# Toeplitz tiles loaded in three bands of rows, their corners cleared once

## The chip, the cores and the metric

The kernel runs on one core of a Trainium2 chip. The core has TensorE (PE in the profile, with its weight loads as PEld), VectorE (DVE), ScalarE (ACT), GpSimd (POOL) and SyncE (SP), and 16 DMA engines that move data between HBM and the on-chip memory (SBUF). A DMA is issued by an instruction on SP's, ACT's or POOL's queue; its completion raises a semaphore by 16. The metric is the device time of one execution in microseconds. The kernel before takes 1203.58 us, the median of three runs (1203.11 to 1207.49).

## The reference

The reference is one layer of a vision model on 64 images of 3 x 224 x 224. Each image is cut into 196 patches; the real part of each patch's Fourier transform is projected to 192 channels, and a class token and position embeddings are added, which gives 197 tokens of 192 channels. Then

```python
h = tok(x)
h = h + attn(layernorm(h))     # a causal convolution along the tokens, one filter per channel
h = h + ffn(layernorm(h))      # a shared expert and the best two of eight routed experts
```

The change touches the second line only. Its filter K of 197 taps per channel comes from a state space model (64 complex states a channel), and the reference convolves by Fourier transforms of twice the length:

```python
K = einsum('dn,dnl->dl', coef, exp(dA[:, :, None] * ell))
y = ifft(fft(u, 2 * L) * fft(K, 2 * L))[..., :L].real   # y[l] = sum over s <= l of K[l - s] u[s]
```

## The kernel before

The kernel has three stages, each a block of instruction streams, one per engine; a stage begins when all engines have finished the one before.

**embed** (lines 197 to 738) works on 16 groups of four images: SP loads pixels into slots in `area` and `spare`, PE projects, ACT and DVE evict, DVE and POOL compute the layer norm (DVE mean and variance, POOL the reciprocal root, semaphore `nb_ready`), and ACT and DVE write the normalized tokens to `u` (98 tokens by two halves on partitions). Beside that the 210 filter taps of each channel are computed. SP writes them to HBM (`taps`), with 98 zeros behind them, reads them back, and, after POOL has interleaved the channels by twos, writes `tap_pairs` (L299). At the end of embed SP issues the loads of the first six Toeplitz tiles, DVE waits for `nb_ready` and normalizes the last four pieces (L732), then waits for the first tap of each channel (`k<-taps`) and computes the class token's own part `yc` (L737), which ACT stores (L429).

**mix** (lines 748 to 841) does the convolution as matrix products. The 192 channels go in 24 groups of 8. A group's Toeplitz tile holds, for each channel, 98 rows r and 196 columns t with the value K[195 - r - t], which is zero from t = 196 - r on; one more row serves the class token. Since consecutive rows are the same taps shifted by one, the load is a DMA with overlapping source rows. For each channel PE multiplies `u` (stationary, 64 images) with the tile read backwards (L807 and L811), ACT evicts the first half of a group's channels (L831, semaphore `y0`), DVE the second (L841, `y1`). PE may use a PSUM bank for group n only when the evictions of group n - 2 are done.

Ten tiles are held: six in `area` (`NEARLY`), four of their own (`toeplitz`). Groups 0 to 5 and then 6 to 11 use the six, groups 12 to 23 the four in turn. SP's order is a fixed one: groups 0 to 2 at the end of embed, then the second half of `tap_pairs`, then (once PE has read the last pixels) groups 3 to 5; in mix groups 12 to 15 at once, then 6 to 11, each once the group that used its tile before is done (semaphore `conv1`, raised by PE), then 16 to 23 likewise, then two pieces of weights for the next stage. After group 11 ACT stores the first 16 images of the first half (L745, two DMAs of 16 rows), after group 23 pieces of the second half, of 3 and of 13 images.

**feed_forward** does the rest. It begins with loads of what mix has stored.

Each tile is loaded by two DMAs of `load_toeplitz` (L188): L191 moves 98 rows, in each of them four runs (one per pair of channels) of 2 x 196 numbers, 1568 B; L193 moves the single row, four runs. Both raise the tile's semaphore by 16, so PE waits for 32 per use. The loads of before that matter for the count of packets: at the start (L281) `freq`, `pw`, `fa` and `fx` on SP, 72 rows of one run each; 18 pixel loads (L162) and two of `xe` (L273), 128 rows of one run each; two stores of zeros (L291), 96 rows of one run each. On ACT (L339 to L344): `ssm`, `signs`, `ident` of 128 rows, `cls` of 3, `add` and `pos` of 98, one run in each row.

Of the kernel before, what the change touches and what calls it, by code (L numbers as in the profile page):

```python
# [23 lines left out]
HALF = NPATCH // 2  # L24
# [12 lines left out]
GI = 4  # L37
NG = B // GI
# [13 lines left out]
TC = NPATCH  # L52
DQ = DH // 2
SKIP = KL - SEQ
RW = SKIP + 1 + HALF + TC
AREA = max(12 * GT, NPATCH * DQ)
NEARLY = AREA // (CG * TC)
# [123 lines left out]
def toeplitz_slots(area):  # L181

    size = CG * TC
    return [area[0:HALF + 1, i * size:(i + 1) * size].rearrange("p (q c t w) -> p q c t w", q=2, c=CG // 4, w=2)
            for i in [*range(NEARLY // 2, NEARLY), *range(NEARLY // 2)]]


def load_toeplitz(queue, pairs, tile, n, landed):  # L188

    at, step = n * CG * RW, (2 * RW, CG // 2)  # L190
    queue.dma_start(tile[0:HALF].rearrange("p q c t w -> p (q c) (t w)"),  # L191
                    bass.AP(pairs.tensor, at + 2 * (SKIP + 1), [(2, HALF), step, (1, 2 * TC)])).then_inc(landed, 16)
    queue.dma_start(tile[HALF:HALF + 1].rearrange("p q c t w -> p (q c) (t w)"),  # L193
                    bass.AP(pairs.tensor, at + 2 * SKIP, [(RW * D, 1), step, (1, 2 * TC)])).then_inc(landed, 16)


def embed(nc, io, u, area, taps, pairs, resid, mixed, consts, early_in, row_out, yc, spare, weights):

    with ExitStack() as ctx:
        def sb(name, shape, dt=F32):  # L200
# [42 lines left out]
        at = 2 * NSLOT * GT - AREA  # L243
# [283 lines left out]
        def _(dve):  # L527
# [193 lines left out]
            for at in range(NG + 2):  # L721
# [5 lines left out]
                if 0 <= at - 2:  # L727
                    finish(at - 2)
            g = NG - 1
            dve.wait_ge(s["nb_ready"], NG)  # L730
            for n in range(GI, 2 * GI):
                last = nc.vector.tensor_scalar(u[0:HALF, n % 2, GI * g + n // 2], h[g % NH][:, n // 2, n % 2],  # L732
# [12 lines left out]
        queue.dma_start(rows, y[q * B + first:q * B + last].rearrange("p l d -> p (l d)")).then_inc(done, 16)  # L745


def mix(nc, u, area, y_stored, pairs, mixed, early_in, row_out, spare, block_stored, io, weights):

    with ExitStack() as ctx:  # L750
        def sb(name, shape, dt=F32):
            return ctx.enter_context(nc.sbuf_tensor(name, shape, dt))

        def sem(name):
            return ctx.enter_context(nc.semaphore(name))

        CQ = CG // 2
        HG = NCG // 2
        NTAP = 4
        t = [sb(f"toeplitz{i}", [HALF + 1, 2, CQ // 2, TC, 2]) for i in range(NTAP)]  # L760
        early = toeplitz_slots(area)
        y = [x[:, 0:NPATCH * DQ].rearrange("p (l d) -> p l d", l=NPATCH) for x in (spare, area)]
        ps = ctx.enter_context(nc.psum_tensor("conv", [128, 4, 512], F32))
        t_in = [sem(f"t_in{i}") for i in range(NTAP)]
        conv0, conv1, y0, y1 = (sem(n) for n in ("conv0", "conv1", "y0", "y1"))
        block = ctx.enter_context(nc.Block())

        def channel(n, q, c):
            return n // HG * DH + q * DQ + n % HG * CQ + c

        @block.sync
        def _(sp):
            def load(n):
                if n < HG:
                    load_toeplitz(sp, pairs, early[n % NEARLY], n, early_in[n % NEARLY])
                else:
                    load_toeplitz(sp, pairs, t[n % NTAP], n, t_in[n % NTAP])

            for n in range(HG, HG + NTAP):
                load(n)  # L780
            for n in range(NEARLY, HG):
                sp.wait_ge(conv1, n - NEARLY + 1)
                load(n)
            for n in range(HG + NTAP, NCG):
                sp.wait_ge(conv1, n - NTAP + 1)
                load(n)
            for n in range(2):
                load_weights(sp, io, weights, n)
            sp.wait_ge(row_out, 16 * 4)

        @block.tensor
        def _(pe):
            for n in range(NCG):
                if n < HG:
                    tile = early[n % NEARLY]
                    pe.wait_ge(early_in[n % NEARLY], 32 * (n // NEARLY + 1))
                else:
                    tile = t[n % NTAP]
                    pe.wait_ge(t_in[n % NTAP], 32 * ((n - HG) // NTAP + 1))
                for bank, (done, used) in enumerate(((conv0, y0), (conv1, y1))):  # L800
                    if n >= 2:
                        pe.wait_ge(used, n - 1)
                    for c in range(2 * bank, 2 * bank + 2):
                        col = (c % 2) * TC
                        for q in range(2):
                            o = ps[q * B:(q + 1) * B, 2 * (n % 2) + bank, col:col + TC]
                            nc.tensor.matmul(o, u[0:HALF + 1, 0, :, channel(n, q, c)], tile[:, q, c // 2, ::-1, c % 2],  # L807
                                             start=True, stop=False)
                        for q in range(2):
                            o = ps[q * B:(q + 1) * B, 2 * (n % 2) + bank, col + HALF:col + TC]  # L810
                            last = nc.tensor.matmul(o, u[0:HALF, 1, :, channel(n, q, c)],  # L811
                                                    tile[0:HALF, q, c // 2, ::-1, c % 2][:, 0:HALF],
                                                    start=False, stop=True)
                    last.then_inc(done, 1)

        def out_view(n, bank):
            at = n % HG * CQ + 2 * bank
            return y[n // HG][:, :, at:at + 2].rearrange("p l c -> p c l")

        def sums(n, bank):  # L820
            return ps[:, 2 * (n % 2) + bank, 0:2 * TC].rearrange("p (c l) -> p c l", c=2)

        @block.scalar
        def _(act):
            for n in range(NCG):
                if n == HG:
                    act.wait_ge(y0, HG)
                    act.wait_ge(y1, HG)
                    store_mixed(act, y[0], mixed, 0, block_stored, 0, FIRST_IMAGES)
                act.wait_ge(conv0, n + 1)  # L830
                nc.scalar.mul(out_view(n, 0), sums(n, 0), 1.0 / SCALE).then_inc(y0, 1)  # L831
            act.wait_ge(y0, NCG)
            act.wait_ge(y1, NCG)
            store_mixed(act, y[1], mixed, 1, block_stored, 0, BLOCK_IMAGES)
            store_mixed(act, y[1], mixed, 1, y_stored, BLOCK_IMAGES, FIRST_IMAGES)

        @block.vector
        def _(dve):
            for n in range(NCG):
                dve.wait_ge(conv1, n + 1)  # L840
                nc.vector.tensor_scalar(out_view(n, 1), sums(n, 1), 1.0 / SCALE, None, ALU.mult).then_inc(y1, 1)  # L841


# [1185 lines left out]
def build(nc, io, out):  # L2029
    taps = nc.dram_tensor("taps", (D, RW), F32, kind="Internal").ap()  # L2030
    pairs = nc.dram_tensor("tap_pairs", (D // 2, RW, 2), F32, kind="Internal").ap()
    resid = nc.dram_tensor("resid", (NTOK, D), F32, kind="Internal").ap()
    mixed = nc.dram_tensor("mixed", (4, NTOK, DQ), F32, kind="Internal").ap()
    routed = nc.dram_tensor("routed", (XROWS, RX // 2), U32, kind="Internal").ap()
    parts = nc.dram_tensor("parts", (2 * NTOK, D), F32, kind="Internal").ap()
    with ExitStack() as outer:
        y_stored = outer.enter_context(nc.semaphore("y_stored"))

        area = outer.enter_context(nc.sbuf_tensor("area", [128, AREA], F32))
        spare = outer.enter_context(nc.sbuf_tensor("spare", [128, NPATCH * DQ], F32))  # L2040
        consts = load_constants(nc, io, outer)
        weights = {"stage": [outer.enter_context(nc.sbuf_tensor(f"stage{i}", [128, W_EXPERT], F32)) for i in range(2)],
                   "in": [outer.enter_context(nc.semaphore(f"stage_in{i}")) for i in range(2)]}
        block_stored = outer.enter_context(nc.semaphore("block_stored"))
        row_out = outer.enter_context(nc.semaphore("row_out"))
        early_in = [outer.enter_context(nc.semaphore(f"early_in{i}")) for i in range(NEARLY)]
        with ExitStack() as ctx:

            u = ctx.enter_context(nc.sbuf_tensor("u", [128, 2, B, D], F32))
            yc = ctx.enter_context(nc.sbuf_tensor("yc", [1, D], F32))  # L2050
            embed(nc, io, u, area, taps, pairs, resid, mixed, consts, early_in, row_out, yc, spare, weights)
            mix(nc, u, area, y_stored, pairs, mixed, early_in, row_out, spare, block_stored, io, weights)
        feed_forward(nc, io, spare, area, block_stored, y_stored, weights, resid, mixed, routed, parts, out, consts)


# [109 lines left out]
```

## Time and profile before

| | |
|---|---|
| median of three runs | 1203.58 us |
| the profiled execution | 1206.15 us, span 1204.3 us |
| PE busy | 1064.2 us (88%) |
| DVE busy | 900.5 us (75%) |
| POOL busy | 666.6 us (55%) |
| ACT busy | 563.3 us (47%) |
| DMA, SP's queue (q1) | 145.31 MB, 43.3% of 16 engines' span |
| DMA, ACT's queue (q10) | 12.93 MB, 4.1% |
| embed | 0 to 227.3 us |
| mix | 227.3 to 310.1 us, its last matmul ends at 303.6 |
| feed forward | 310.1 us to the end |

The page gives busy time by engine, then the span in 40 slices of 30.1 us with a digit for the busy tenths of each engine, the clock that TensorE was granted (1.0 is 2.4 GHz, 0.5 is 1.2 GHz) and the share of DMA. Further views cut the trace: a table by stages, a table of who waited for whom, the instructions in order of time, and the DMA queues in a stretch, with the number of packets, their MB and the time that they took as a share of 16 engines. A line such as L191 is a line of the kernel. In a timeline row the numbers ahead are the start and the length in us, and a bracket at the end gives the idle time before it and what ended it.

### The profile page before, as it was taken

The numbers are of one execution on the slowest core, as the hardware profiler recorded it, in microseconds if no ns is written. First come the engines' busy times: TensorE is split into PE (matmuls) and PEld (weight loads), VectorE is DVE, ScalarE is ACT, GpSimd is POOL, SyncE is SP. The second block draws the span as 40 slices with busy tenths as digits, with TensorE's granted clock in tenths as the row PEclk, the third lists the DMA queues.
The fourth block names the chain that finished last, engine by engine and source line by source line (L and its number), as shares of the span: only waits on it lengthen the run. The fifth ranks groups of instructions, "written<-read, shape, count | busy, mean of one in ns | idle before, by whom it ended". The sixth has DMA issues, their size and how long they took to land. (4 is left out here: it accounts for less than half of the span.)

```text
span 1204.3 us, 25710 instructions
## 1 busy us (share of the span) xinstructions
PE 1064.2 (88%) x8503; PEld 757.0 (63%) x8504; DVE 900.5 (75%) x2723; ACT 563.3 (47%) x1076; POOL 666.6 (55%) x682
## 2 busy tenths in 40 slices
PE   5978999487189998999799899699999999989997
PEld 5867889486156665565566566466666666656665
DVE  6999866222358878888778787578888888885898
ACT  1243533222255465556455454256666656553332
POOL 0124422000138777877778776148778788775453
PEclk9989899788689999999999999899999999999999
DMA  8687686979888434544333221734444444435997
GB/s 310 222 273 229 224 279 163 243 146 218 189 184 203 137 81 120 143 110 123 94 104 101 81 64 51 218 100 131 137 136 143 131 133 143 138 110 160 310 297 231
DMA packets 204100, 199.01 MB, mean 165 GB/s; under 512 B 69832, under 2 KB 182730, under 8 KB 203718
## 3 DMA queue, kind: packets, MB, share of 16 engines
q1 hardware_dynamic: 169280, 145.31, 43.3%
q0 software_dynamic: 19488, 39.17, 9.5%
q10 hardware_dynamic: 15206, 12.93, 4.1%
q8 instruction: 71, 1.16, 0.4%
q14 instruction: 55, 0.45, 0.1%
HBM read 123.82 MB, written 74.65 MB: 165 GB/s over the span
## 5 line engine op out<-in xcount | busy, mean ns | idle before, releaser
L1760 POOL DMA_INDIRECT parts<-unit_yu,unit_token x208 | 224.8, 1081 | 60.9 <-issue 59.1
L1325 POOL DMA_INDIRECT routed<-rows_w,slot x198 | 218.0, 1101 | 63.9 <-issue 63.8
L1177 PE MATMUL pso<-ffn_w_hi,hh 128*128 128x192 f16 x456 | 113.5, 249 | 31.0 <-DVE hl L1507 23.5
L1502 DVE SCALAR_TENSOR_TENSOR hf<-psu,sg 128x512 f32<-128x512 f32 x114 | 78.7, 691 | 82.5 <-PE psu L1162 48.5
L442 POOL TENSOR_TENSOR e_rs<-e_ve,mhalf 98x8 f32<-98x8 f32 x16 | 49.6, 3099 | 139.3 <-DVE e_ve L680 131.1
L1249 ACT ACTIVATE sg<-psg 128x512 f32<-128x512 f32 x114 | 68.1, 598 | 107.2 <-PE psg L1162 107.1
L1162 PE MATMUL psg<-xt,ffn_w_hi 128*128 128x512 f16 x342 | 115.0, 391 | 0.0
L1177 PE MATMUL pso<-ffn_w_hi,hl 128*128 128x192 f16 x456 | 113.7, 249 | 0.0
L1177 PE MATMUL pso<-ffn_w_lo,hh 128*128 128x192 f16 x456 | 113.5, 249 | 0.0
L1162 PE MATMUL psu<-xt,ffn_w_hi 128*128 128x512 f16 x342 | 111.9, 382 | 0.0
L390 ACT ACTIVATE u<-spare,e_nb,e_rs 98x192 f32<-98x192 f32 x124 | 56.2, 535 | 94.0 <-POOL e_nb L444 78.8
L512 PE MATMUL ps<-w,area 128*98 128x192 f32 x528 | 99.1, 331 | 0.0
L1507 DVE TENSOR_TENSOR hl<-hf,hh 128x512 f16<-128x512 f32 x114 | 89.3, 783 | 0.3 <-ACT hh L1255 0.3
L1162 PE MATMUL psg<-xt,ffn_w_lo 128*128 128x512 f16 x228 | 89.1, 391 | 0.0
L1725 ACT ACTIVATE unit_yu<-u_out,unit_gates 128x192 f32<-128x192 f32 x104 | 38.1, 418 | 107.1 <-DVE unit_gates L1802 103.3
L1162 PE MATMUL psu<-xt,ffn_w_lo 128*128 128x512 f16 x228 | 86.9, 381 | 0.0
L512 PEld LDWEIGHTS ps<-w,area 128*98 128x98 f32 x528 | 82.1, 167 | 4.9
L1974 POOL TENSOR_TENSOR end_part<-end_part 128x768 f32<-128x768 f32 (+1 forms) x25 | 49.0, 1959 | 51.3 <-DMA end_part<-parts 51.3
L1177 PEld LDWEIGHTS pso<-ffn_w_hi,hh 128*128 128x128 f16 x456 | 44.9, 99 | 46.6 <-DVE hl L1507 33.0
L1255 ACT CAST hh<-hf 128x512 f16<-128x512 f32 x114 | 70.0, 614 | 7.7 <-DVE hf L1502 6.7
L1162 PEld LDWEIGHTS psu<-xt,ffn_w_hi 128*128 128x128 f16 x342 | 33.8, 99 | 41.3 <-issue 1.6
L1827 DVE SCALAR_TENSOR_TENSOR unit_h<-u_up,stage 128x512 f32<-128x512 f32 x52 | 36.0, 692 | 29.4 <-ACT stage L1733 23.9
(248 smaller groups left out, 3038.4 us busy)
## 6 DMA issues: line engine op xcount, KB each, us to landing
unit_xu<-routed SPq DMA_DIRECT2D x53, 392.0 KB
end_part<-parts SPq DMA_DIRECT2D x48, 384.0 KB, 5.2
area<-in_xa_dram SPq DMA_DIRECT2D x33, 392.0 KB, 5.4
area<-in_xb_dram SPq DMA_DIRECT2D x33, 392.0 KB, 7.0
resid<-spare ACTq DMA_DIRECT2D x32, 294.0 KB
hin<-resid SPq DMA_DIRECT2D x24, 384.0 KB
yin<-mixed SPq DMA_DIRECT2D x96, 96.0 KB
area<-tap_pairs SPq DMA_DIRECT2D x12, 600.2 KB
```

Of the source, the lines that this page charges most:

```text
L390: last = nc.scalar.activation(u[0:HALF, n % 2, GI * g + n // 2], h[g % NH][:, n // 2, n % 2], ACT.Identity, bias=nb[g % NH][:, n], scale=r ...
L442: nc.gpsimd.tensor_tensor(rs[i][:], ve[i][:], mhalf[:], ALU.pow).then_inc(s["rs_ready"], 1)
L512: nc.tensor.matmul(out, xa[(C * g + c) % NSLOT][:, t], w32[:, c], start=(plain and c == 0 and k == 0), stop=False, skip_group_check=True)
L1162: last = nc.tensor.matmul(ps[:, m % 2], wt[:, k, cols], xt[b % XR][:, x], start=(a == 0), stop=(a == 4))
L1177: last = nc.tensor.matmul(o, hx[m % 2][:, ts], wd[k][:, m], start=(a == 0 and m == 0 and t % 2 == 0), stop=(a == 2 and m == NSH - 1), skip ...
L1249: nc.scalar.activation(sg[c % 2][:], psg[:, c % 2], ACT.Silu, scale=1.0 / SCALE).then_inc(s["sg_ready"], 1)
L1255: nc.scalar.copy(hh[c % 2][:], hf[c % 2][:]).then_inc(s["hh_ready"], 1)
L1325: nc.gpsimd.indirect_dma_start(out=routed[:, :], out_offset=bass.IndirectOffsetOnAxis(ap=slot[q][:, k, t:t + 1], axis=0), in_=rows_w[q][:, ...
L1502: nc.vector.scalar_tensor_tensor(out=hf[i][:], in0=psu[:, i], scalar=1.0 / SCALE, in1=sg[i][:], op0=ALU.mult, op1=ALU.mult).then_inc(s["hf ...
L1507: nc.vector.tensor_tensor(hl[c % 2][:], hf[c % 2][:], hh[c % 2][:], ALU.subtract).then_inc(s["hl_ready"], 1)
L1760: nc.gpsimd.indirect_dma_start(out=parts[:, :], out_offset=bass.IndirectOffsetOnAxis(ap=token[q][:, k:k + 1], axis=0), in_=y[q][:, k, :], ...
L1974: nc.gpsimd.tensor_tensor(y[i][:, 0, 0:nt], y[i][:, 0, 0:nt], y[i][:, 1, 0:nt], ALU.add).then_inc(pair_added, 1)
```

## The change

The load of the 98 rows becomes three loads, of rows 0 to 31, 32 to 63 and 64 to 97, and each takes only the columns that hold a number other than zero in its first row: 196, 164 and 132 (runs of 1568, 1312 and 1056 B). The load of the single row stays. The columns that are no longer loaded, the corners, are written with zeros by DVE once for each of the ten tiles, by two memsets per tile; later loads of the same tile leave them alone. The six tiles in `area` are cleared at the end of embed, after PE has read the last pixels and before DVE waits for `nb_ready`; the four others in mix, before DVE's first eviction. A semaphore `corners` counts the memsets, and PE waits on it at the first use of each tile. The tile's semaphore now reaches 64 per use.

```diff
+BANDS = ((0, 32, TC), (32, 64, TC - 32), (64, HALF, TC - 64))
+BAND_DMAS = len(BANDS) + 1
+
+def clear_corners(nc, tile, done):
+
+    for first, last, width in BANDS[1:]:
+        nc.vector.memset(tile[first:last, :, :, width:TC], 0.0).then_inc(done, 1)
+
 def load_toeplitz(queue, pairs, tile, n, landed):
 
     at, step = n * CG * RW, (2 * RW, CG // 2)
-    queue.dma_start(tile[0:HALF].rearrange("p q c t w -> p (q c) (t w)"),
-                    bass.AP(pairs.tensor, at + 2 * (SKIP + 1), [(2, HALF), step, (1, 2 * TC)])).then_inc(landed, 16)
+    for first, last, width in BANDS:
+        queue.dma_start(tile[first:last, :, :, 0:width].rearrange("p q c t w -> p (q c) (t w)"),
+                        bass.AP(pairs.tensor, at + 2 * (SKIP + 1 + first),
+                                [(2, last - first), step, (1, 2 * width)])).then_inc(landed, 16)
     queue.dma_start(tile[HALF:HALF + 1].rearrange("p q c t w -> p (q c) (t w)"),
                     bass.AP(pairs.tensor, at + 2 * SKIP, [(RW * D, 1), step, (1, 2 * TC)])).then_inc(landed, 16)
...
             g = NG - 1
+            dve.wait_ge(s["tokens_ready"], GI * NG)
+            for tile in toeplitz_slots(area):
+                clear_corners(nc, tile, corners)
             dve.wait_ge(s["nb_ready"], NG)
...
                     tile = early[n % NEARLY]
-                    pe.wait_ge(early_in[n % NEARLY], 32 * (n // NEARLY + 1))
+                    pe.wait_ge(early_in[n % NEARLY], 16 * BAND_DMAS * (n // NEARLY + 1))
+                    if n < NEARLY:
+                        pe.wait_ge(corners, 2 * n + 2)
                 else:
                     tile = t[n % NTAP]
-                    pe.wait_ge(t_in[n % NTAP], 32 * ((n - HG) // NTAP + 1))
+                    pe.wait_ge(t_in[n % NTAP], 16 * BAND_DMAS * ((n - HG) // NTAP + 1))
+                    if n < HG + NTAP:
+                        pe.wait_ge(corners, 2 * (NEARLY + n - HG) + 2)
...
             for n in range(NCG):
                 dve.wait_ge(conv1, n + 1)
+                if n == 0:
+                    for tile in t:
+                        clear_corners(nc, tile, corners)
                 nc.vector.tensor_scalar(out_view(n, 1), sums(n, 1), 1.0 / SCALE, None, ALU.mult).then_inc(y1, 1)
```

## Rows read from the trace of the kernel before

**Rows 1.** Stages: bounds, length, busy us (instructions), PE's clock, DMA share, GB/s.

```profile
core 0: us, PE busy (x) PEld busy (x) DVE busy (x) ACT busy (x) POOL busy (x), PEclk, DMA share, GB/s
211.00:227.30 16.30, 0.14 (x4) 0.04 (x2) 5.22 (x24) 4.63 (x11) 2.57 (x3) 0.65 0.90 252
227.30:243.90 16.60, 16.55 (x192) 15.62 (x192) 4.18 (x6) 5.08 (x6) 0.00 (x0) 0.83 0.95 232
243.90:247.30 3.40, 0.00 (x0) 0.00 (x0) 0.80 (x1) 0.00 (x0) 0.00 (x0) 0.90 0.95 214
247.30:252.00 4.70, 4.69 (x38) 3.73 (x40) 0.45 (x1) 0.83 (x1) 0.00 (x0) 0.50 0.94 211
```

**Rows 2.** Waits from 180 to 345 us: waiter, awaited, us in all, times, longest.

```profile
PE conv L807 <- DMA toeplitz<-tap_pairs: 8.2, 5, 6.6
...
PE conv L807 <- DMA area<-tap_pairs: 3.5, 1, 3.5
```

**Rows 3.** PE's timeline in mix: start, length, instruction, count, idle time before.

```profile
247.31 0.93 PE L807 MATMUL conv<-area,u 99*64 99x196 f32 x4 [3.45 <-DMA area<-tap_pairs]
...
251.29 0.86 PE L807 MATMUL conv<-area,u 99*64 99x196 f32 x4
...
259.46 0.31 PEld L807 LDWEIGHTS conv<-area,u 99*64 99x64 f32 x4 [0.26 <-DMA area<-tap_pairs]
...
264.23 0.55 PE L807 MATMUL conv<-toeplitz,u 99*64 99x196 f32 x4
...
280.54 0.93 PE L807 MATMUL conv<-toeplitz,u 99*64 99x196 f32 x4 [6.62 <-DMA toeplitz<-tap_pairs]
...
301.00 0.63 PE L807 MATMUL conv<-toeplitz,u 99*64 99x196 f32 x4 [0.65 <-DMA toeplitz<-tap_pairs]
...
303.23 0.37 PE L811 MATMUL conv<-toeplitz,u 98*64 98x98 f32 x4
```

**Rows 4.** SP's timeline: issues of Toeplitz loads, the first two and the last early one.

```profile
210.90 0.31 SPq L191 DMA_DIRECT2D area<-tap_pairs  x1
211.26 0.66 SPq L193 DMA_DIRECT2D area<-tap_pairs  x1
...
247.57 2.17 SPq L193 DMA_DIRECT2D area<-tap_pairs  x1
```

**Rows 5.** DMA queues from 0 to 33 us: packets, MB, share of 16 engines.

```profile
q1 hardware_dynamic: 3440, 8.73, 73.0%
q10 hardware_dynamic: 662, 0.59, 6.0%
```

**Rows 6.** DMA queues from 304 to 318 us, ACT's queue.

```profile
q10 hardware_dynamic: 64, 1.20, 42.8%
```

**Rows 7.** DMA queues from 233 to 243 us, Toeplitz loads alone.

```profile
DMA packets 1485, 2.23 MB, mean 223 GB/s; under 512 B 60, under 2 KB 1485, under 8 KB 1485
...
q1 hardware_dynamic: 1485, 2.23, 94.2%
```

**Rows 8.** DMA queues from 259.5 to 260 us, the last Toeplitz packets of group 11.

```profile
DMA packets 15, 0.02 MB, mean 47 GB/s; under 512 B 0, under 2 KB 15, under 8 KB 15
...
q1 hardware_dynamic: 15, 0.02, 12.8%
```

**Rows 9.** DMA queues from 1130 to 1140 us, rows of 768 B.

```profile
q1 hardware_dynamic: 3675, 2.74, 88.1%
```

**Rows 10.** DMA queues from 15 to 20 us, pixel loads, runs of 3136 B.

```profile
q1 hardware_dynamic: 726, 2.03, 102.9%
```

**Rows 11.** DMA queues from 211 to 224 us, ACT's queue.

```profile
q10 hardware_dynamic: 1597, 0.74, 20.6%
```

**Rows 12.** DVE: the only kind of memset (groups by form), then its timeline.

```profile
L615 DVE MEMSET u<- 128x96 f32 x1 | 0.1, 138 | 0.2 <-DVE u L614 0.2
...
214.78 0.17 DVE L680 TENSOR_SCALAR e_ve<-e_mv 98x8 f32<-98x8 f32 x1
...
223.67 0.35 DVE L737 SCALAR_TENSOR_TENSOR yc<-k,uc 1x192 f32<-1x192 f32 x1 [5.39 <-DMA k<-taps]
```

More of the change, by code:

```diff
@@ L185, in toeplitz_slots, with embed @@
             for i in [*range(NEARLY // 2, NEARLY), *range(NEARLY // 2)]]
+BANDS = ((0, 32, TC), (32, 64, TC - 32), (64, HALF, TC - 64))
[3 more added lines that the diff above has]
+        nc.vector.memset(tile[first:last, :, :, width:TC], 0.0).then_inc(done, 1)
 def load_toeplitz(queue, pairs, tile, n, landed):
     at, step = n * CG * RW, (2 * RW, CG // 2)
-    queue.dma_start(tile[0:HALF].rearrange("p q c t w -> p (q c) (t w)"),
-                    bass.AP(pairs.tensor, at + 2 * (SKIP + 1), [(2, HALF), step, (1, 2 * TC)])).then_inc(landed, 16)
+    for first, last, width in BANDS:
+        queue.dma_start(tile[first:last, :, :, 0:width].rearrange("p q c t w -> p (q c) (t w)"),
+                        bass.AP(pairs.tensor, at + 2 * (SKIP + 1 + first),
+                                [(2, last - first), step, (1, 2 * width)])).then_inc(landed, 16)
     queue.dma_start(tile[HALF:HALF + 1].rearrange("p q c t w -> p (q c) (t w)"),
                     bass.AP(pairs.tensor, at + 2 * SKIP, [(RW * D, 1), step, (1, 2 * TC)])).then_inc(landed, 16)
-def embed(nc, io, u, area, taps, pairs, resid, mixed, consts, early_in, row_out, yc, spare, weights):
+def embed(nc, io, u, area, taps, pairs, resid, mixed, consts, early_in, corners, row_out, yc, spare, weights):
     with ExitStack() as ctx:
@@ L745, in store_mixed, with mix @@
         queue.dma_start(rows, y[q * B + first:q * B + last].rearrange("p l d -> p (l d)")).then_inc(done, 16)
-def mix(nc, u, area, y_stored, pairs, mixed, early_in, row_out, spare, block_stored, io, weights):
+def mix(nc, u, area, y_stored, pairs, mixed, early_in, corners, row_out, spare, block_stored, io, weights):
     with ExitStack() as ctx:
@@ L2045, in build @@
         row_out = outer.enter_context(nc.semaphore("row_out"))
+        corners = outer.enter_context(nc.semaphore("corners"))
         early_in = [outer.enter_context(nc.semaphore(f"early_in{i}")) for i in range(NEARLY)]
@@ L2050, in build @@
             yc = ctx.enter_context(nc.sbuf_tensor("yc", [1, D], F32))
-            embed(nc, io, u, area, taps, pairs, resid, mixed, consts, early_in, row_out, yc, spare, weights)
-            mix(nc, u, area, y_stored, pairs, mixed, early_in, row_out, spare, block_stored, io, weights)
+            embed(nc, io, u, area, taps, pairs, resid, mixed, consts, early_in, corners, row_out, yc, spare, weights)
+            mix(nc, u, area, y_stored, pairs, mixed, early_in, corners, row_out, spare, block_stored, io, weights)
         feed_forward(nc, io, spare, area, block_stored, y_stored, weights, resid, mixed, routed, parts, out, consts)
```

## The prediction, made before the change was run

> **What bounds the kernel now.** The page's slices first: PE is at nine tenths almost everywhere, with a dip from 210 to 330 us. That dip holds the only stage the diff touches, so I read it by stages [rows 1]. From 211 to 227.3 PE is idle while embed ends; from 227.3 to 243.9 it is solid; then 3.4 us empty, and DMA is at 0.95 all that while. The table of waits says who is late: PE waits 3.5 us for a tile in `area` and 8.2 us in five waits for tiles in `toeplitz` [rows 2]. PE's timeline places them [rows 3]: 3.45 us ahead of channel group 6 (247.31), 6.62 us ahead of group 16 (280.54), and the other 1.6 us in four small ones, the last 0.65 us ahead of group 23 (301.00). The last convolution ends at 303.60. So the mix stage is bound by the Toeplitz loads already; SP's timeline agrees, as its issues stall for 2.17 us and the like, against 0.31 to 0.66 us when the queue is empty [rows 4]. The order of loading is groups 0 to 5, 12 to 15, 6 to 11, 16 to 23; group 6 is the eleventh tile, group 11 the sixteenth. What follows mix waits for it as before, so a shift of its end is taken one for one.
>
> **On how many DMA engines a load runs.** The DMA view counts packets, and the surplus over one packet per contiguous run tells the engines. From 0 to 33 us ACT's queue carries loads of 128 rows (three), 98 (two) and 3 (one): 583 runs, but 662 packets [rows 5]. The surplus of 79 is 3 x 16 + 2 x 14 + 3. SP's queue carries 20 loads of 128 rows, two of 96 and four of 72: 3040 runs, 3440 packets; the surplus of 400 is 22 x 16 + 4 x 12. From 304 to 318 us ACT stores two pieces of 3 rows and two of 13: 32 runs, 64 packets, so 3 and 13 [rows 6]. Every case is the largest number up to 16 that divides the row count: 128 and 96 give 16, 98 gives 14, 72 gives 12, 13 gives 13, 3 gives 3. (Sharing the rows out by a rounded-up quotient would give 14 for 98 too, but 15 for 72; the count would then be 3452.) The Toeplitz loads fit: 98 x 4 + 4 = 396 runs of 1568 B a tile, and 2.23 MB in 1485 packets [rows 7] is 1502 B a packet; 14 + 4 small packets a tile give 1500 B, 16 + 4 would give 1493, 16 + 16 give 1451.
>
> By the same reading the new bands run like this: 32 rows on 16 engines, 32 rows on 16, and the last, rows 64 to 97, are 34 = 2 x 17 rows: **two engines**. No row shows a 34-row load, so this is a reading carried one step on.
>
> The Trainium skill states such a rule (DMA: Bandwidth & Descriptors, "Why a DMA increments its semaphore by 16 and not by 1"): the engine count is the largest number up to 16 dividing the slowest dimension of both sides, and on the SP and ACT queues it is always the lowest-numbered engines. By it the pair would be the same for every tile, which the sum below comes to also; the same section names an exception for GpSimd's queue, rows shared out by the rounded-up quotient, which would put 34 rows on 12 engines and give the time of the first rival.
>
> **The change part by part.** *The band of 34 rows.* 34 x 4 = 136 runs of 1056 B, 68 on each of two engines per tile. Those two also carry 8 runs of 1568 B, 8 of 1312 B, one of the single-row load and 4 small packets: 85 runs, 96.4 KB. Today the busiest engines carry 28 + 1 runs a tile, 45 KB, and 3.59 tiles (1485 / 414) pass in 10 us, so 2.79 us a tile [rows 7].
>
> Price of a run: with all engines busy a Toeplitz packet takes 101.5 ns (0.942 x 16 x 10 us / 1485). When nearly all engines have finished, from 259.5 to 260 us, 15 packets, none small, take 68.3 ns each for 1568 B [rows 8]; the pair will mostly run nearly alone, as the other engines have only 16 or 17 runs a tile. A 768 B packet in the last phase takes 38.4 ns [rows 9]. Between these two, 1056 B comes to 49 ns. So 68 x 49 = 3.33 us; 8 x 85 ns (midway from 68 to 101.5, as there the others are active) = 0.68; 8 x 70 = 0.56; the single row and small packets 0.16. **T = 4.7 us a tile.** Lower bound: the best rate per engine in the trace, from 15 to 20 us, 2.03 MB in 5 us over 16 engines, 25.4 GB/s [rows 10], gives 96.4 KB / 25.4 = 3.8 us. Upper: the rate of the crowded stretch, 223 GB/s over 14 engines, 15.9 GB/s [rows 7], gives 6.1 us. I take 4.7 because the row of few engines is the nearest.
>
> *Where it bites.* The loads start at 210.9 [rows 4]; from 211 to 224 us the other queue takes 0.206 x 16 x 13 / 14 = 3.1 us of each engine [rows 11], with the tap pairs about 3.5. SP cannot run far ahead: its last issue of group 11 ends at 249.74 [rows 4], while two engines are still at work until 260 [rows 8], 10.3 us or 3.7 tiles of 31 packets later, so some 115 packets stand on an engine. That is 1.3 of the new tiles, so SP gets through the six loads of embed when 4.7 tiles have passed, 211 + 3.5 + 4.7 x 4.7 = 237, and the end of embed, which all engines share, goes from 227.3 to about 238. This is hidden: PE then finishes groups 0 to 5 at 238 + 16.6 = 254.5, but the eleventh tile (group 6) lands at 211 + 3.5 + 11 x 4.7 = 266. The sixteenth (group 11) lands at 289.7. From there:
> - group 11 at 4.0 us, the pitch of group 6 today, which runs after its wait at 1.2 GHz (247.31 to 251.29 [rows 3]; the granted clock is 0.50 from 247.3 to 252 [rows 1]): 293.7
> - from the start of group 12 (264.23) to that of group 16 (280.54) 16.3 us pass today [rows 3], with the store of the first half and one tile in them; 1.9 more for the longer tile, 18.2: 311.9
> - seven tiles more, 7 x 4.7 = 32.9: 344.8; the last group 4.2 to its end: 349.0.
>
> In short the end is 236.2 + 24 T. Today 303.6; **+45.4 us**.
>
> *Fewer zeros.* 16.7% of the bytes go (98 x 196 against 32 x 196 + 32 x 164 + 34 x 132), all of it already inside T; it helps only engines that wait for the pair.
>
> *48 more issues on SP* (two a tile): 15 to 32 us of SP at 0.31 to 0.66 us [rows 4], hidden under SP's own stalls for the pair. The tap pairs, which stand behind three tiles, land near 229 and are hidden under the 237 above.
>
> *Clearing the corners.* 12 memsets in embed, 8 in mix, of 256 and 512 elements. The only row of the kind is 96 elements in 138 ns [rows 12]: by elements 1.1 us a tile (6.6 and 4.4 us), by instructions 0.28 (1.7 and 1.1). I take the upper. In embed VectorE is free from 214.95, so it ends by 221.5, the four normalizations at 222.8, ahead of `yc`, which waits for taps until 223.67 [rows 12]. In mix the first eviction and the `y1` behind it come up to 4.4 us late, PE would wait some 1.3 us in group 2; group 6 isn't there before 266, which hides that. PE's waits on `corners` are met earlier than the loads. Without that cover it would be about 1 us.
>
> The profiled execution took 1206.15 us with a span of 1204.3, 2.6 above the median of 1203.58; 45.4 on the span is 45.4 on the median: **1249 us**.
>
> **The rivals.** *The band is spread over 12 or 16 engines.* Then a tile has about 25 runs an engine, at lengths of 1568 to 1056 B some 2.2 to 2.4 us against PE's 2.39 (groups 10 and 11, 259.46 to 264.23 [rows 3]). The 3.45 us wait goes, with it 2.4 us of slow clock (groups 6 to 9 take 11.9 us up to 259.2, four at 2.39 are 9.5) and 0.3 before group 10, and the four waits of 1.6 us at the end: 7.7 us faster, less 0.2 for the corners: 1196. It decides once the busiest engine needs under 2.8 us a tile. For it: 16.7% fewer bytes on the resource that ends last. Against: every count of [rows 5, 6]. Chance 0.06.
> *Two engines, but another pair from load to load.* The mean load is then as in the first rival, a tile's latency 3.3 us longer; most of the waits stay, some 1200. Against: when the loads drain, at 259.5, only 0.128 x 16 = 2 engines are left working [rows 8], as it must be where the single-row loads always fall on the same few. Chance 0.03.
> *The pair, at a fixed cost per packet.* If 1056 B takes as long as 1568 B crowded, 85 x 90 ns = 7.7 us a tile, and the end is 117.4 us later: 1321. It decides from about 65 ns a run upward; for it, that 768 B at 38 ns and 1568 B at 101 ns are not one rate; against, 68 ns with few engines. Chance 0.06.
>
> **How the numbers follow.** The pair at T from 3.8 to 6.1 has the other 0.85: 236.2 + 24 x 3.8 is 23.8 us late, 1227; at 6.1 us 79, 1283. I give 1224 to 1285. A difference of 0.5% (6 us) is what a measurement of this kernel tells from none: faster 0.06, same 0.03, slower 0.91.
>
> **What would show it.** Right: from 235 to 290 us DMA at three or four tenths where it was at 0.95, about 110 GB/s (518 KB in 4.7 us) instead of 223; PE waiting some 2 us or more for nearly every tile from group 6 on, at half clock; SP leaving embed near 237. A tile then has 396 runs and 16 + 16 + 2 + 4 small packets. Wrong: DMA still near nine tenths, or tiles closer than 3.8 us. A tile spacing of 4.7 us with an end other than 236.2 + 24 T would mean that the chain through the store of the first half is not as I put it.

## The result, and the profile after the change

The changed kernel takes **1254.99 us** (median of 8 runs, 1253.01 to 1258.74), the kernel before 1204.56 us beside it (8 runs, 1200.91 to 1207.58): a ratio of 1.0421, 95% interval 1.0401 to 1.0441. The profiled execution took 1255.2 us with a span of 1253.3.

The page of the changed kernel first: busy time by engine, DMA's share in 40 slices of 31.3 us, and SP's queue (packets, MB, share of 16 engines).

```profile
PE 1082.1 (86%) x8503; PEld 765.1 (61%) x8504; DVE 905.3 (72%) x2743; ACT 563.0 (45%) x1076; POOL 666.4 (53%) x682
...
DMA  8777686445469853454423331434444444445897
...
q1 hardware_dynamic: 169760, 142.85, 40.5%
```

PE is busy 18 us longer for the same work, and DMA stands at 4 to 5 tenths in the four slices from 219 to 345 us, although the kernel is waiting for loads there. The queue also tells on how many engines the loads ran: it holds 480 packets more than before, whose total is 169280. The runs of a tile are 396 in both kernels, so the surplus per tile rose by 480 / 24 = 20, from 14 + 4 to 38 = 16 + 16 + 2 + 4. The band of 34 rows runs on two engines.

The table by stages shows what that does (start and end, length, busy us of PE, PEld, DVE, ACT and POOL, PE's clock, DMA share, GB/s). These are the rows that answer [rows 1]; the last one spans the whole convolution, first to last matmul.

```profile
235.00:240.00 5.00, 0.00 (x0) 0.00 (x0) 0.00 (x0) 0.00 (x0) 0.00 (x0) 0.50 0.37 105
245.00:250.00 5.00, 4.68 (x52) 4.19 (x48) 3.61 (x9) 1.11 (x2) 0.00 (x0) 0.76 0.41 107
265.00:270.00 5.00, 0.00 (x0) 0.00 (x0) 0.00 (x0) 0.00 (x0) 0.00 (x0) 0.50 0.40 107
320.00:325.00 5.00, 4.76 (x40) 3.50 (x38) 0.82 (x1) 0.83 (x1) 0.00 (x0) 0.50 0.37 107
...
241.09:354.34 113.25, 80.44 (x768) 67.00 (x768) 21.77 (x31) 20.14 (x24) 0.00 (x0) 0.68 0.44 105
```

The same last row of the kernel before:

```profile
227.29:303.60 76.31, 64.53 (x768) 60.40 (x768) 19.16 (x23) 20.17 (x24) 0.00 (x0) 0.87 0.83 187
```

DMA stood at 0.95 and some 230 GB/s; now 0.37 to 0.41 and 105 to 107 GB/s, with every engine of the core idle in two of the four stretches of 5 us. The last convolution ends 50.7 us later (354.34 against 303.60), and the two long rows split that: the convolution begins 13.8 us later; the same 768 matmuls are busy for 15.9 us more, at a mean granted clock of 0.68 instead of 0.87; and PE's idle time among them is 113.25 - 80.44 = 32.8 us against 11.8, 21.0 us more. What follows mix takes 899.0 us in this execution, against 900.7 before.

The waits of PE from 205 to 360 us (waiter, awaited, us in all, times, longest) answer [rows 2]:

```profile
PE conv L826 <- DMA area<-tap_pairs: 16.7, 6, 11.8
PE conv L826 <- DMA toeplitz<-tap_pairs: 15.6, 8, 9.0
PE conv L826 <- DVE spare L863: 0.6, 1, 0.6
```

And PE's timeline (start, length, instruction, idle time before it) answers [rows 3]: groups 0, 2, 6, 8, 11, 16, 22 and 23, and the last matmul.

```profile
241.09 0.93 PE L826 MATMUL conv<-area,u 99*64 99x196 f32 x4 [27.91 <-PEq L211]
...
250.29 0.63 PE L826 MATMUL conv<-area,u 99*64 99x196 f32 x4 [0.61 <-DVE spare L863]
...
270.55 0.93 PE L826 MATMUL conv<-area,u 99*64 99x196 f32 x4 [11.79 <-DMA area<-tap_pairs]
...
280.30 0.63 PE L826 MATMUL conv<-area,u 99*64 99x196 f32 x4 [2.25 <-DMA area<-tap_pairs]
...
294.04 0.93 PE L826 MATMUL conv<-area,u 99*64 99x196 f32 x4 [0.16 <-DMA area<-tap_pairs]
...
316.82 0.93 PE L826 MATMUL conv<-toeplitz,u 99*64 99x196 f32 x4 [9.02 <-DMA toeplitz<-tap_pairs]
...
344.83 0.63 PE L826 MATMUL conv<-toeplitz,u 99*64 99x196 f32 x4 [2.12 <-DMA toeplitz<-tap_pairs]
...
350.15 0.92 PE L826 MATMUL conv<-toeplitz,u 99*64 99x196 f32 x4 [2.08 <-DMA toeplitz<-tap_pairs]
...
353.81 0.53 PE L830 MATMUL conv<-toeplitz,u 98*64 98x98 f32 x4
```

Group 6 waits 11.8 us, group 16 9.0 us, and from group 16 to group 23 seven tiles come in 33.33 us: 4.76 us a tile. But of the twelve groups 7 to 11 and 17 to 23, eight wait only 0.2 to 0.7 us, and four wait 1.2 to 2.3 us. A group takes 4.0 to 4.2 us at the clock of 0.50 that the table shows, so PE fills most of the 4.76 us with slow work; the delay is only in part idle time. Reading only the waits (32.3 us now, 11.7 before) would find 21 of the 51 us.

The two engines can be seen at work. The DMA view from 320 to 325 us, about one tile, has 40 slices of 0.125 us with a digit each for the busy tenths of the 16 engines; the second line is SP's queue in a stretch from 322.4 to 324.8 us:

```profile
DMA  1211349669999997322111111111111111111112
...
q1 hardware_dynamic: 104, 0.11, 13.4%
```

All engines are busy together for about 1 us; for most of the rest one tenth is left. In the second line that is 0.134 x 16 = 2.1 engines, and a packet takes 0.134 x 16 x 2.4 us / 104 = 49.5 ns there. So the tile that PE waits for hangs on two engines while the others have finished.

SP's timeline (start, length, issue, count) answers [rows 4]:

```profile
212.71 1.12 SPq L202 DMA_DIRECT2D area<-tap_pairs  x3
...
236.71 3.44 SPq L205 DMA_DIRECT2D area<-tap_pairs  x1
...
300.82 8.11 SPq L202 DMA_DIRECT2D toeplitz<-tap_pairs  x3
```

From the third tile on and up to group 11, the last issue of a tile takes 2.9 to 4.2 us (once 2.0), where one of 0.7 us stands at the start. The prediction reads such stalls as SP standing before a full queue, and this fits it. The last early issue ends at 240.15, and PE begins the convolution 0.9 us later. The first one begins at 212.71 instead of 210.90, as the last pixel matmul ended 2.1 us later in this execution than in that of before.

VectorE's timeline answers [rows 12] (the first of the twelve memsets in embed, two of those behind it, the normalizations and `yc`):

```profile
217.10 0.27 DVE L195 MEMSET area<- 32x256 f32 x1
217.54 0.86 DVE L195 MEMSET area<- 34x512 f32 x2 [0.16 <-issue]
...
223.18 1.25 DVE L747 TENSOR_SCALAR u<-spare,e_rs,e_nb 98x192 f32<-98x192 f32 x4
224.93 0.34 DVE L752 SCALAR_TENSOR_TENSOR yc<-k,uc 1x192 f32<-1x192 f32 x1 [0.50 <-DMA k<-taps]
```

The memsets take 6.0 us (217.10 to 223.14), and `yc` still waits 0.5 us for the taps behind them: they cost nothing there.

### The profile page after: what moved, and what is told of

Read it like the earlier page. It is cut to its first block and busy times, and to the rows that moved or that the text cites. A ratio compares the mean times of both kernels' runs of the same rounds, so it can differ in the third digit from the quotient of the medians.

```text
span 1253.3 us, 25780 instructions
## 1 busy us (share of the span) xinstructions
PE 1082.1 (86%) x8503; PEld 765.1 (61%) x8504; DVE 905.3 (72%) x2743; ACT 563.0 (45%) x1076; POOL 666.4 (53%) x682
## 5 line engine op out<-in xcount | busy, mean ns | idle before, releaser
L1782 POOL DMA_INDIRECT parts<-unit_yu,unit_token x208 | 225.8, 1086 | 59.1 <-issue 59.1
L1747 ACT ACTIVATE unit_yu<-u_out,unit_gates 128x192 f32<-128x192 f32 x104 | 38.1, 418 | 105.0 <-DVE unit_gates L1824 101.5
L826 PE MATMUL conv<-area,u 99*64 99x196 f32 x192 | 34.8, 448 | 45.2 <-PEq L211 27.9
```

Source lines behind the costliest of these rows:

```text
L1782: nc.gpsimd.indirect_dma_start(out=parts[:, :], out_offset=bass.IndirectOffsetOnAxis(ap=token[q][:, k:k + 1], axis=0), in_=y[q][:, k, :], ...
```

## The experiments

The theory was that of the prediction: the number of engines is the largest number up to 16 that divides the rows of a load, always the same lowest engines, and the pair that the 34 rows get sets the pace of the stage. The rivals: the time comes from something else in the change (the 48 further issues, the corners, a fixed price per packet), or the loads of few engines land on different ones in turn.

### Cutting the band of 34 rows elsewhere

Three kernels, equal to the changed one in bytes, runs and cleared corners; only the last band is cut in two, at row 96, 97 or 95. The edit below is that for row 96; a list `CORNERS`, not shown, keeps the memsets as they were.

```diff
-BANDS = ((0, 32, TC), (32, 64, TC - 32), (64, HALF, TC - 64))
+BANDS = ((0, 32, TC), (32, 64, TC - 32), (64, 96, TC - 64), (96, HALF, TC - 64))
```

> The band of 34 rows is cut into 32 and 2 rows, five loads a tile; bytes and corners as in the changed kernel. Theory (34 rows run on two engines): 32 rows run on 16, the 2 rows put 4 runs on each of two, so the busiest engine has 8 + 8 + 8 + 4 + 1 = 29 runs and 37 KB a tile, 2.35 us at today's 15.9 GB/s, about PE's own pace; 1196 to 1200 us, tile spacing near 2.4 us, DMA at eight or nine tenths. Rival (more and shorter loads are what costs, by SP's issues or a price per load): one load a tile more than the changed kernel, so 1255 us or above. Rival (clearing the corners on VectorE costs): unchanged corners, so 1255 us.

Measured: 1199.45 us, ratio to the kernel before 0.9971 (0.9954 to 0.9988). The 55 us are gone, with 72 issues and 864 packets more than in the kernel before and the same corners as in the changed one. So neither issues nor corners nor the number of packets made the changed kernel slow. PE's timeline of this kernel (groups 0, 14 and 16, and the last matmul):

```profile
231.11 0.93 PE L827 MATMUL conv<-area,u 99*64 99x196 f32 x4 [17.57 <-PEq L212]
...
269.66 0.62 PE L827 MATMUL conv<-toeplitz,u 99*64 99x196 f32 x4 [1.86 <-ACT area L851]
278.33 0.78 PE L827 MATMUL conv<-toeplitz,u 99*64 99x196 f32 x4 [3.75 <-DMA toeplitz<-tap_pairs]
...
298.68 0.37 PE L831 MATMUL conv<-toeplitz,u 98*64 98x98 f32 x4
```

No wait is left at groups 6 to 11. Embed ends at 231.1 (228.99 in a second profile) instead of 227.3. Most of that is not the change's: the last pixel matmul ends 2.4 us later in this execution, and from there to the first convolution matmul 17.6 us pass (17.5 in the second profile), against 16.2 and 16.4 in two profiles of the kernel before. The 1.2 to 1.4 us that are left fit SP, whose five issues take 2.4 us a tile or more:

```profile
224.97 2.01 SPq L203 DMA_DIRECT2D area<-tap_pairs  x4
227.02 0.56 SPq L206 DMA_DIRECT2D area<-tap_pairs  x1
```

> As split32_2, but the cut is 33 and 1 rows. Theory of the divisor: 33 rows run on 11 engines with 12 runs each, the one row on 4; the busiest has 8 + 8 + 12 + 1 + 1 = 30 runs, 38 KB; 1197 to 1202 us. Rival (row counts must be a multiple of 16 or 32 to be spread at all): 33 rows on few engines, 1240 us or above.

Measured: 1204.83 us, ratio 1.0004 (0.9979 to 1.0029), the time of before; the range expected was missed by 3 us, and why it is slower than the cut at row 96 stays open. The packets (170072) make 33 a tile more than before, 51 = 16 + 16 + 11 + 4 + 4: the 33 rows go to eleven engines. Three divisors thus give three kernels: two engines 1255 us, eleven 1205, sixteen 1199.

> As split32_2, but the cut is 31 and 3 rows; same bytes, same number of loads. Theory of the divisor: 31 is prime, so 124 runs of 1056 B a tile stand on one engine: 124 x 49 ns + 16 runs 1.3 us + 0.3 = 7.7 us a tile, 24 tiles of 3.0 us more than the changed kernel, about 1325 us (1300 to 1345). Rival (the number of loads, their bytes or the spread over partitions decide): the same as split32_2, within 5 us.

Measured: 1323.02 us (one run, as for every kernel below that has no ratio). One row more or less between two loads costs 124 us. The surplus is 40 = 16 + 16 + 1 + 3 + 4, so 31 rows run on one engine. PE's timeline (groups 6, 7, 16 and 23) has 51.66 us for seven tiles, 7.38 us each, and here the waits do come to 3 us per tile:

```profile
297.92 0.93 PE L827 MATMUL conv<-area,u 99*64 99x196 f32 x4 [24.83 <-DMA area<-tap_pairs]
305.37 0.93 PE L827 MATMUL conv<-area,u 99*64 99x196 f32 x4 [3.26 <-DMA area<-tap_pairs]
...
358.53 0.93 PE L827 MATMUL conv<-toeplitz,u 99*64 99x196 f32 x4 [9.90 <-DMA toeplitz<-tap_pairs]
...
410.19 0.92 PE L827 MATMUL conv<-toeplitz,u 99*64 99x196 f32 x4 [3.54 <-DMA toeplitz<-tap_pairs]
```

### Always the same engine?

Two loads of 17 rows: by the theory each runs on one engine. If that were another engine for each load, the pair's work would be shared as with 34 rows.

```diff
+BANDS = ((0, 32, TC), (32, 64, TC - 32), (64, 81, TC - 64), (81, HALF, TC - 64))
```

> As split32_2, but the 34 rows are cut into 17 and 17. The divisor gives one engine for each. If a load always takes the lowest engines, both stand on the same one: 136 runs at 48 ns (7.36 us a tile in split31_3, less 1.4 for the other runs, over 124) and 1.4 are 7.9 us a tile, 0.6 more than in split31_3 in 24 tiles: 1337 us (1325 to 1350). Rival (the engine changes from load to load): 68 runs on each of two, as in the changed kernel, 1250 to 1260 us, or less.

Measured: 1331.37 us. The packet total is that of the changed kernel (38 a tile, now 16 + 16 + 1 + 1 + 4), the bytes are the same, and still it is 76 us slower. Both loads sit on one engine, and on the same one. The DMA view of a stretch between two bursts, from 375 to 376.6 us, has one engine's share where the changed kernel had two, 0.066 x 16 = 1.06:

```profile
q1 hardware_dynamic: 36, 0.04, 6.6%
```

PE's timeline (groups 17 and 22) has 38.48 us for five tiles, 7.70 us each:

```profile
375.00 0.93 PE L827 MATMUL conv<-toeplitz,u 99*64 99x196 f32 x4 [3.79 <-DMA toeplitz<-tap_pairs]
...
413.48 0.92 PE L827 MATMUL conv<-toeplitz,u 99*64 99x196 f32 x4 [3.56 <-DMA toeplitz<-tap_pairs]
```

### Bytes or packets?

The load of before, cut as 32 + 32 + 34 rows at its full width: 85 runs a tile on the pair as in the changed kernel, but of 1568 B each.

```diff
+ROWS_OF = ((0, 32), (32, 64), (64, HALF))
...
-    queue.dma_start(tile[0:HALF].rearrange("p q c t w -> p (q c) (t w)"),
-                    bass.AP(pairs.tensor, at + 2 * (SKIP + 1), [(2, HALF), step, (1, 2 * TC)])).then_inc(landed, 16)
+    for first, last in ROWS_OF:
+        queue.dma_start(tile[first:last].rearrange("p q c t w -> p (q c) (t w)"),
+                        bass.AP(pairs.tensor, at + 2 * (SKIP + 1 + first),
+                                [(2, last - first), step, (1, 2 * TC)])).then_inc(landed, 16)
```

> The kernel before with its load of 98 rows cut into 32, 32 and 34, full width, no corners cleared: the pair of engines gets 85 runs of 1568 B a tile. Theory (a run on a nearly lone engine costs by its bytes, 20.4 GB/s as in the changed kernel): 133 KB in 6.5 us a tile against 4.73, 24 x 1.8 = 43 us more than the changed kernel, 1298 us (1283 to 1305, the low end by 68 ns a run). Rival (a price per run): 4.73 us a tile as in the changed kernel, 1255 us; the narrower bands then gained nothing.

Measured: 1290.73 us, 36 us over the changed kernel for the same number of runs. PE's timeline (groups 16 and 23): seven tiles in 43.43 us.

```profile
338.34 0.92 PE L813 MATMUL conv<-toeplitz,u 99*64 99x196 f32 x4 [8.69 <-DMA toeplitz<-tap_pairs]
...
381.77 0.86 PE L813 MATMUL conv<-toeplitz,u 99*64 99x196 f32 x4 [2.71 <-DMA toeplitz<-tap_pairs]
```

From 352 to 355 us, between two bursts, 96 packets, none small, take 13.5% of 16 engines: two engines again, and 67.5 ns a packet, where the 1056 B of the changed kernel took 49.5.

```profile
q1 hardware_dynamic: 96, 0.15, 13.5%
```

Four kernels now have a busiest engine that works nearly alone. Its bytes per tile are worked out from the bands as in the prediction:

| kernel | runs on that engine | KB on it | us a tile | GB/s |
|---|---|---|---|---|
| the change (34 rows, 1056 B) | 85 | 96.4 | 4.76 | 20.3 |
| 32 + 32 + 34 at 1568 B | 85 | 133.3 | 6.20 | 21.5 |
| 31 + 3 | 145 | 159.8 | 7.38 | 21.7 |
| 17 + 17 | 153 | 168.2 | 7.70 | 21.8 |

The rate is almost one number. A fixed price per packet would have given the first two the same pace; it is out.

### Is the 98 the trouble of the kernel before?

98 rows run on 14 engines. Two kernels cut them by rows alone, at full width, with no corners and no byte fewer: 96 + 2 and 32 + 32 + 32 + 2.

```diff
+ROWS_OF = ((0, 96), (96, HALF))
```

> The kernel before with its load of 98 rows cut into 96 and 2, full width, no corners cleared. Theory (the busiest engine sets a tile's time): 96 rows put 24 runs on each of 16 engines, the 2 rows 4 more on two of them, the single row 1: 29 runs, as before (28 + 1), so no change, 1202 to 1206 us. Rival (what counts is how many engines share the bytes, 16 for 14): 2.79 x 14 / 16 = 2.44 us a tile, 1197 to 1200 us.

Measured: 1207.09 us, ratio 1.0029 (1.0010 to 1.0048). That is 1 us above the range expected, and by the interval a little slower than before: sixteen engines instead of fourteen bring no gain. The expectation's reason, that the two engines which also take the 2 rows carry as many runs as before, fits; it was not separated from the price of one more load a tile. PE still waits at group 6, here 5.42 us. The DMA view of 233 to 243 us shows one thing that was not expected:

```profile
DMA packets 1591, 2.37 MB, mean 237 GB/s; under 512 B 80, under 2 KB 1591, under 8 KB 1591
...
q1 hardware_dynamic: 1591, 2.37, 108.0%
```

The packets of 16 engines take 108.6 ns each (1.08 x 160 us / 1591) where those of 14 took 101.5 ([rows 7]), and the rate is 237 GB/s against 223. The share passes 100%, so packets of one engine overlap in these records; a share near or above 1 says that the loads are crowded, not how much is left.

> The load of before cut by rows alone, 98 -> 32 + 32 + 32 + 2 at the full 196 columns, nothing cleared, no byte fewer. It tells whether the 3.5 us that the bands 32/32/32/2 gained come from the bytes left out or from the cutting. Theory (bytes): the two lowest engines still carry about 28 to 29 runs of 1568 B a tile, as before, so the waits at groups 6 and 16 stay (3 to 7 us each) and the time is that of before, 1203 to 1207. Rival (the cutting, or SP's longer row of issues, spreads the loads better): 1199 to 1201, with the wait at group 6 gone.

Measured: 1214.76 us, ratio 1.0082 (1.0053 to 1.0110): slower, and neither expectation. The cut alone costs 8.6 us against the kernel before beside it (1206.12, 18 runs). Its profile is of its quickest run (1207.19), but the stage from the last pixel matmul to the last convolution matmul takes 98.2 us in it, against 92.5 in the first profile of the kernel before; what follows is short there, 896.0 us against 900.7. PE's timeline of it has both waits, at groups 6 and 16, longer than or near those of [rows 3]:

```profile
251.39 0.93 PE L813 MATMUL conv<-area,u 99*64 99x196 f32 x4 [6.90 <-DMA area<-tap_pairs]
283.65 0.92 PE L813 MATMUL conv<-toeplitz,u 99*64 99x196 f32 x4 [6.03 <-DMA toeplitz<-tap_pairs]
```

SP's timeline of it has the load of group 6 begin at 237.86; in the second profile of the kernel before (below) that was 232.26. SP's lateness alone does not make the wait, though: in the second profile of the bands 32/32/32/2 the load of group 6 begins later still, at 238.94 (the second line), and PE does not wait for it.

```profile
237.86 2.01 SPq L196 DMA_DIRECT2D area<-tap_pairs  x4
238.94 2.02 SPq L203 DMA_DIRECT2D area<-tap_pairs  x4
```

> The bands of 32/32/32/2 once more, beside the kernel above on one chip and with a second profile. Theory: 1198 to 1201 again, stage from last pixel matmul to last convolution 84 to 87 us against 90 to 93 for the full-width cut. Rival (the first gain was the chip's own scatter): 1202 to 1206.

Measured: 1202.23 us, ratio 0.9976 (0.9954 to 0.9998), beside the kernel above on one chip. The number lies in the rival's range, but the kernel before took 1206.12 us there, and the ratio is the one found first: the gain is small, but not the scatter between chips. Cut alike, the kernel that leaves out the zeros and clears the corners is 12.5 us faster than the one that loads them. So the 3.5 to 3.9 us that the bands of 32 gain are the remainder of two terms: fewer bytes, with the clearing paid for, give some 12, and the cut into more loads takes some 9. Which part of the 9 is SP's time and which the further packets was not separated. The stage from the last pixel matmul to the last convolution matmul is 87.8 us in this profile, a little over the 84 to 87 expected, against 85.5 in the first profile of the same kernel.

> The kernel before, unchanged, with a second profile: it tells how far one profile of a kernel differs from another. Theory: stage from the last pixel matmul to the last convolution 90 to 93 us, the rest after it 899 to 904 us. If the stage comes to 88 or 89 us, the gains that single profiles of the other variants show are smaller than they look.

Measured: 1201.77 us, and a stage of 87.4 us (90 to 93 expected) against 92.5 in the first profile of the kernel before. So the second profiles of this kernel and of the bands 32/32/32/2, 87.4 and 87.8 us, show no difference in the stage, and the gain of the bands rests on the medians alone. PE's timeline (groups 6 and 16, the last matmul):

```profile
244.76 0.64 PE L807 MATMUL conv<-area,u 99*64 99x196 f32 x4 [0.27 <-DMA area<-tap_pairs]
...
276.04 0.93 PE L807 MATMUL conv<-toeplitz,u 99*64 99x196 f32 x4 [6.16 <-DMA toeplitz<-tap_pairs]
...
298.63 0.37 PE L811 MATMUL conv<-toeplitz,u 98*64 98x98 f32 x4
```

The 3.45 us at group 6 of [rows 3] are nearly gone. The DMA view from 233 to 243 us shows faster loads:

```profile
DMA packets 1610, 2.42 MB, mean 242 GB/s; under 512 B 70, under 2 KB 1610, under 8 KB 1610
```

Here 1610 / 414 = 3.89 tiles pass in 10 us, 2.57 us a tile; in [rows 7] it was 2.79. At the same share of 94.2% a packet takes 93.6 ns here and took 101.5 there. The same program's loads differ by 8% between two executions, and eleven tiles of that are 2.4 us; why they do stays open. The runs of the kernel before lie from 1197.7 to 1211.3 in these comparisons, those of 32/32/32/2 from 1196.9 to 1206.0. That the former scatter more because they hang on the loads' pace fits this, but was not shown.

### Two attempts at a better cut

First, bands of 64, 32 and 2 rows: one issue a tile less, 6% more bytes, one memset a tile. Second, the same with embed's six tiles loaded whole as before, which need no clearing.

```diff
+BANDS = ((0, 64, TC), (64, 96, TC - 64), (96, HALF, TC - 64))
+CORNERS = ((64, HALF, TC - 64),)
```

> Bands of 64 rows (full width), 32 and 2 rows: four loads a tile, as many as the changed kernel, one memset a tile. The pair has 16 + 8 + 4 + 1 = 29 runs, 39 KB. Theory (in split32_2 SP's five issues a tile, about 2.45 us, set the end of embed and then the pace): four issues are 2.0 us, so embed ends near 228 instead of 231 and the time is 1195 to 1198 us. Rival (the bytes set it): 5% more bytes than split32_2 on the busiest engines, 1199.5 us or above.

Measured: 1205.70 us, ratio 1.0009 (0.9989 to 1.0030): missed by 8 us. The theory's price for the issues failed: four of them take not 2.0 but 2.3 us a tile, nearly as long as five (the first tile behind `tap_pairs`):

```profile
217.94 1.64 SPq L203 DMA_DIRECT2D area<-tap_pairs  x3
219.63 0.62 SPq L206 DMA_DIRECT2D area<-tap_pairs  x1
```

Embed does end at 226.12, 5 us before that of 32/32/32/2, but 3.7 of these are the pixel matmuls' earlier end in this execution; from there to the convolution 16.3 us pass, 1.3 fewer. And PE's timeline has a wait at group 6:

```profile
246.72 0.93 PE L827 MATMUL conv<-area,u 99*64 99x196 f32 x4 [4.57 <-DMA area<-tap_pairs]
```

> The six tiles of embed are loaded whole as in the kernel before (two issues, 98 rows on 14 engines), which also leaves zeros in their corners; all later loads go in bands of 64, 32 and 2 rows, and VectorE clears only the four tiles of mix, one memset each. Theory: embed ends at 227.3 as before, the eleventh tile lands at 211 + 3.5 + 6 x 2.79 + 5 x 2.4 = 243 as PE needs it, so the wait of 3.45 us, 2.4 us of slow clock and the 1.6 us of small waits at the end go: 1195 to 1198 us. Rival (the end of mix is set by the store of the first half, which moves with nothing): 1200 to 1203 us.

Measured: 1205.06 us, ratio 1.0003 (0.9980 to 1.0026): missed likewise. Group 6 starts at 245.62, where 243 was expected, behind a wait of 2.59 us. In both, the eleventh tile lands near 246, though embed had ended at 226.12 and 226.50. What this stage lacks is the tile, not the start. But the last matmuls of the three profiles (32/32/32/2 and these two) end within 1.1 us of each other (299.05, 300.16, 299.33), while the executions took 1200.23, 1203.10 and 1205.34 us: what follows the last convolution matmul, which none of these edits touches, took 899.4, 901.0 and 904.1 us. Most of the difference between these executions thus lies behind the stage, and why stays open. Both kernels ran their loads crowded (DMA shares of 106 and 108% from 233 to 243 us), 32/32/32/2 at 72% in the same stretch. That the looser queue makes the difference is a guess.

Of all that ran, the bands 32/32/32/2 with cleared corners are the only kernel faster than the one before: by 3.5 and 3.9 us of the medians in two comparisons, 0.2 to 0.3%, both intervals below 1.

## Why the prediction was right, and where it was off

The forecast was 1249 us, 45.4 above the kernel before; measured were 1254.99 us, 50.4 above it.

**The pair of engines** held: 2 for 34 rows by the packets and by the share of 13.4%, and 2, 11, 1 and 1 for 34, 33, 31 and 17 rows in the experiments. The rule that the Trainium skill states for it (DMA: Bandwidth & Descriptors, "Why a DMA increments its semaphore by 16 and not by 1": the largest divisor up to 16, and the lowest-numbered engines on the SP and ACT queues) agrees with each of these counts, and its second half fits the two loads of 17 rows, which share one engine; that this engine is the lowest-numbered one no run here shows. The first rival (spread over 12 or 16 engines) would have needed another surplus than 38; the second (another pair in turn) falls with 17 + 17; the third (a price per packet) with the full-width 34.

**T, 4.7 us a tile,** was 4.76 over seven tiles. Both bounds (3.8 and 6.1) were far off; taking the row of nearly idle engines [rows 8] over the crowded one decided it. That row has only 15 packets, but its price held: 68.3 ns for 1568 B and, worked out from it, 49 for 1056 B were 67.5 and 49.5 ns on the two engines.

**The chain 236.2 + 24 T** gave 349.0; the end was 354.34, 5.3 us later. From group 6 on it ran nearly as worked out: from group 6 to 11 the tiles came 4.70 us apart, from group 12 to 16 it took 18.8 us instead of 18.2, and the last seven tiles 33.3 instead of 32.9. The other 4.3 us stand at group 6 already, which came at 270.55 instead of 266.2. Of these, 1.8 are the loads' own later start in that execution (212.71 against 210.90 in [rows 4]). The term that was mis-sized is the 3.5 us allowed for the other queue: the view of [rows 11], moved by these 1.8 us, shows ACT's queue with 27.4% from 212.8 to 225.8 us where 20.6% had been counted, which by the prediction's own formula is 4.5 us, 1.0 more. The last 1.5 us before group 6 stay open.

```profile
q10 hardware_dynamic: 1863, 0.87, 27.4%
```

**PE's start** at about 238 was 241.09; the same 1.8 and 1.0 us are in it. SP's last early issue ended at 240.15 against 237.

**PE's waits.** The forecast of "some 2 us or more for nearly every tile" missed: eight of the twelve behind groups 6 and 16 are 0.2 to 0.7 us. The prediction used the pitch of 4.0 us at half clock itself, and 4.7 - 4.0 leaves 0.7. It should have said that the loss shows as slow matmuls. The end did not suffer, as it was built on the loads.

**The corners** were hidden in embed (6.0 us, upper value 6.6). In mix they cost 0.61 us at group 2, where 1.3 was given, and the wait at group 6 swallowed it.

**Fewer zeros and further issues** were counted as nothing, beside the pair, rightly. For the first rival the same reasoning gave 1196, and the nearest kernel that was run, 32/32/32/2, took 1199.45 and 1202.23. That price left out what cutting a load costs, 8.6 us in the full-width cut of 32/32/32/2; SP's issues alone take 2.3 us a tile at four loads (64/32/2) and 2.4 at five, as long as PE's 2.39 us for a group.

**The base.** The sum stood on an execution of 1206.15 us with 3.45 us of wait at group 6, and the second profile shows that this wait comes and goes. Because the end was rebuilt from the loads, it did not matter here; for an edit meant to remove that wait it would.

## What to carry to other kernels

Before a load is cut, work out the number of engines for each piece: on these queues the rows' largest divisor up to 16 decides, 34 rows get 2 and 31 get 1, and one such piece per tile sets the pace at some 21 GB/s for each engine that it gets. Count packets in the profile against contiguous runs; the surplus tells the engines of a load without any experiment, and the DMA share of a short stretch shows them at work. And weigh bytes against the cut: here 17% fewer bytes were worth some 12 us, and cutting the load into four, with no byte fewer, cost 9.

## What the runs showed of the hardware

- An engine nearly alone moves 20.3 to 21.8 GB/s over a whole tile in runs of 1056 to 1568 B, four kernels alike. Between the bursts of the other engines, a run of 1056 B took 49.5 ns and one of 1568 B 67.5 ns.
- Sixteen engines in place of fourteen did not raise the rate of crowded loads: 237 GB/s (96 + 2 rows) against 223 and 242 in two profiles of the kernel before; the packets took longer, 108.6 ns against 101.5 and 93.6.
- A memset on VectorE took 138, 272 and 485 ns (means) for 96, 256 and 512 elements a row in f32, 0.83 ns an element above a fixed 59 ns; the two of a tile cost 1.02 us with their gap of 0.16 us.
- Issues on SP are not free: the five of a tile (32/32/32/2 and the single row) take 0.40 to 0.56 us each where SP does not stall, 2.4 us together, and the four of 64/32/2 take 2.3.
